# Loading the first part of a weight in two pieces, and asking for the second part after the first piece

**Profile.** One profiled execution on the slowest core, in us unless ns is written; L12 is line 12 of the kernel. 1 busy time (PEld: TensorE's weight loads), 2 busy tenths in 40 slices (PEclk: granted clock), 3 DMA queues, 4 the chain that ended last, 5 costly groups with the idle time before them and its releaser, 6 DMA issues.

```text
span 239.2 us, 2957 instructions
## 1 busy us (share of the span) xinstructions
PE 232.4 (97%) x1135; PEld 100.3 (42%) x1135; DVE 126.9 (53%) x260; ACT 35.2 (15%) x68; POOL 23.3 (10%) x50
## 2 busy tenths in 40 slices
PE   7899999999999999999999999999999999999993
PEld 3334743434442443444343533343344254354441
DVE  0101320200755464394783980985298389579983
ACT  2110003131300400102300104300430000010000
POOL 2101010000002000100020030012001101101000
PEclk9999999999999999999999999999999999999999
DMA  5999999999999999999999999999979986824996
GB/s 198 309 409 418 413 417 421 422 418 419 418 419 423 423 420 422 423 423 425 355 387 427 426 419 427 385 390 322 340 301 374 333 349 264 349 93 197 394 373 263
DMA packets 16576, 88.57 MB, mean 370 GB/s; under 512 B 2290, under 2 KB 5490, under 8 KB 6578
## 3 DMA queue, kind: packets, MB, share of 16 engines
q1 hardware_dynamic: 10514, 58.00, 61.1%
q0 software_dynamic: 4160, 29.62, 29.9%
q10 hardware_dynamic: 1888, 0.75, 1.2%
HBM read 54.82 MB, written 33.55 MB: 369 GB/s over the span
## 4 chain that ended last, share of the span: by engine, by line
PE 91%; DMA 5%; SPq 1%; DVE 0%; issue 0%; DVEq 0%
PE out_ps L710 31%; PE g_ps L650 21%; PE g_ps L710 16%; PE bx_ps L679 12%; DMA m_sb<-WT 5%; PE out_ps L665 3%; PE tok_ps L687 3%; PE out_ps L660 2%; PE tok_ps L725 2%; PE bx_ps L693 1%; SPq L238 1%; PE g_ps L665 0%; DVE x_sb L598 0%; PE g_ps L660 0%; PE tok_ps L733 0%
## 5 line engine op out<-in xcount | busy, mean ns | idle before, releaser
L710 PE MATMUL out_ps<-zt_sb,m_sb 128*128 128x512 f32 x168 | 77.7, 597 | 0.0
L598 DVE SCALAR_TENSOR_TENSOR x_sb<-out_ps,bias_sb,x_sb 128x512 f32<-128x512 f32 x74 | 53.5, 748 | 15.3 <-PE out_ps L710 11.2
L650 PE MATMUL g_ps<-m_sb,a_sb 128*128 128x512 f32 x128 | 57.4, 597 | 1.1 <-DVE a_sb L246 0.9
L710 PEld LDWEIGHTS out_ps<-zt_sb,m_sb 128*128 128x128 f32 x168 | 31.0, 190 | 39.1 <-issue 35.5
L710 PE MATMUL g_ps<-zt_sb,m_sb 128*128 128x512 f32 x86 | 41.9, 599 | 0.0
L650 PEld LDWEIGHTS g_ps<-m_sb,a_sb 128*128 128x128 f32 x128 | 23.5, 190 | 30.0 <-issue 28.2
L598 DVE SCALAR_TENSOR_TENSOR x_sb<-g_ps,bias_sb,x_sb 128x512 f32<-128x512 f32 x37 | 27.2, 748 | 14.0 <-PE g_ps L710 12.2
L679 PE MATMUL bx_ps<-x_sb,b_sb 128*32 128x512 f32 x224 | 26.0, 595 | 0.0
L710 PEld LDWEIGHTS g_ps<-zt_sb,m_sb 128*128 128x128 f32 x86 | 15.7, 190 | 19.3 <-issue 17.6
L386 POOL DMA_DIRECT2D out<-x_sb x24 | 12.8, 534 | 99.7 <-DVE x_sb L598 99.7
L436 ACT ACTIVATE m_sb<-out_ps 128x512 f32<-128x512 f32 x28 | 14.5, 602 | 25.6 <-PE out_ps L665 25.6
(11 more groups left out here) (79 smaller groups left out, 102.4 us busy)
## 6 DMA issues: line engine op xcount, KB each, us to landing
x_sb<-xT SPq DMA_DIRECT2D x28, 1024.0 KB, 14.9
out<-x_sb POOLq DMA_DIRECT2D x24, 1024.0 KB, 9.4
m_sb<-WT SPq DMA_DIRECT2D x16, 1024.0 KB, 12.1
out<-x_sb SPq DMA_DIRECT2D x7, 512.0 KB, 3.0
m_sb<-xT SPq DMA_DIRECT2D x3, 1024.0 KB, 17.6
out<-m_sb POOLq DMA_DIRECT2D x3, 1024.0 KB, 9.4
m_sb<-EgT SPq DMA_DIRECT2D x1, 1088.0 KB, 11.1
be_sb<-BeT SPq DMA_DIRECT2D x1, 1024.0 KB, 13.0
```

Of the source, the lines that this page charges most:

```text
L598: dve.scalar_tensor_tensor(out=x, in0=out_bank[OUT_BANK[n]][:, :], scalar=bias_sb[:, c:c + 1], in1=x, op0=ALU.add, op1=ALU.add).then_inc(o ...
L650: mm = pe.matmul(g_ps[q % 2][:, :], a_sb[:, c, :, :].rearrange("p b r -> p (b r)"), w_ring[:, s, i, :], start=(c == 0), stop=(c == CH - 1))
L710: pe.matmul(out_bank[OUT_BANK[n]][:, :], m_sb[:, b // STRIPS, c // QC, b % STRIPS, (c % QC) * P:(c % QC + 1) * P], zt_sb[:, b % Z_SLOTS, : ...
```

**Old kernel.**

| what | before |
|---|---|
| time, median of 3 runs | 241.41 us |
| the profiled execution's own time | 240.89 us |
| its span in the profile | 239.2 us |
| PE (TensorE) busy | 232.4 us, 97% |
| DVE (VectorE) busy | 126.9 us, 53% |
| ACT (ScalarE) busy | 35.2 us, 15% |
| mean rate of transfers | 370 GB/s |

**Reference program.**

```python
B_req = B[ids]; A_req = A[ids]                        # 8 of 64 adapters
y = einsum('bnr,bor->bno', einsum('bni,bri->bnr', x, B_req), A_req)
result = einsum('bnd,od->bno', y, W_base) + b_base    # W_base 2048 x 2048, f32
probs = softmax(einsum('bnd,ed->bne', y, W_gate))
route_w = ...                                         # the two largest, divided by their sum
h = einsum('bnd,erd->bner', y, A_ffn) * route_w[..., None]
delta = einsum('bner,eor->bno', h, B_ffn)
return x + result + delta
```

**Patch.** The load of part 0 of quarter 0 becomes two transfers: chunks 0 to 2 of the part (768 KB) with the new semaphore `w_piece`, and chunk 3 (256 KB) with `w_loaded[0]`. SyncE waits for `w_piece` before it asks for part 1. The multiplication of part 0 waits for both semaphores.

```diff
+        w_piece = sem("w_piece")
...
-            load_w(0, 0)
+
+            sp.dma_start(w_ring[:, 0, 0:QC - 1, :], WT[0, 0, :, 0:QC - 1, :]).then_inc(w_piece, 16)
+            sp.dma_start(w_ring[:, 0, QC - 1:QC, :], WT[0, 0, :, QC - 1:QC, :]).then_inc(w_loaded[0], 16)
             sp.wait_ge(ids_loaded, 16)
             numbers = load_ids(sp, SP_GATHERS)
             for b, index in numbers:
                 gather_a(sp, b, index, FIRST_HALF, a_first if b == SP_GATHERS[0] else a_loaded)
 
-            sp.wait_ge(w_loaded[0], 16)
+            sp.wait_ge(w_piece, 16)
             load_w(0, 1)
...
             def multiply_w(q, s):
                 if q >= 2 and s == 0:
                     pe.wait_ge(g_ready, q - 1)
+                if q == 0 and s == 0:
+                    pe.wait_ge(w_piece, 16)
                 pe.wait_ge(w_loaded[s], 16 * (q + 1))
```

**Forecast.** The prediction took TensorE to bound the kernel, busy 97% of the span, with transfers binding the start; of a 0.74 us pause it took 0.45 off: 241.41 - 0.45 = 240.96 us, range 240.45 to 241.65 in 8 of 10 cases.

**After the run.** The kernel now needs 2.6% more time.

The changed kernel takes 248.07 us (median of 4 runs, 247.72 to 249.12) against 241.39 us before: 6.68 us slower; the ratio is given as 1.0255 (95% interval 1.0215 to 1.0295), and the quotient of the two medians, 1.0277, lies within that interval. The profiled execution itself took 249.12 us, the slowest of the four, with a span of 247.5 us; so its rows show somewhat more loss (8.3 us of span) than the median run has.

What follows compares the result with a forecast made beforehand.

Steps and rivals of the forecast that it cites:

- The first piece lands 0.9 us sooner.: At the start, W's first piece, three quarters of its first part, was estimated to land at about 5.2 us, 0.9 earlier.
- The hole in the transfers from 7.5 to 8.25 us will be filled, and so the third part of W lands near 15.1 us.: Nearly idle transfers (22 GB/s) for 0.75 us should be filled, W's third part landing near 15.1 us.
- A's later halves are all asked for some 0.9 us sooner; they must come sooner too, or the pause ends at 15.52 us.: A's second halves, copied at 15.09 us for 0.43, must come sooner too, or only 0.34 us is won.
- the pause: TensorE's 0.74 us wait for W's third part, from a load due at 15.12 us to 15.86; what can be won.
- Contention may hold up A's first halves, at worst by 1.3 us.: W's second part may delay TensorE's start at 8.61 us by some 0.2 us; at worst 1.3, starting at 9.9.
- the sum: Whole kernel: 0.45 us taken off 241.41 gives 240.96 us, with some 0.2 us possible delay of TensorE's start considered.
- What is won or lost at the start is carried to the end.: From 15.86 us on, TensorE's nearly unbroken chain carries the 0.45 us won to the end.
- A wait costs its own length.: Before W's third part, TensorE's pause of 0.74 us was counted as 0.74 us that can be won.
- its rival on the slow side: W's second part delays A's first halves by 1.3 us; 0.56 us lost, about 242.0 us; chance of slower 0.18.

**Why the prediction was wrong.**

The prediction was 240.96 us with a range of 240.45 to 241.65; the kernel took 248.07 us. W comes in parts of 1 MB on SyncE's queue; A comes in gathers of 64 KB on three queues, and each engine's later gathers bring the later halves of A, which the third and fourth parts of W need. The main cause: the change let SyncE ask for W's third and fourth parts ahead of ScalarE's last gather of A, and the later halves of A were ready at 21.06 us in place of 15.09. TensorE stood still for 4.81 us and then ran at half its clock for some 5.5 us more. With the third and fourth parts held back until ScalarE had asked, and the second part left as early as the change puts it, A was ready at 14.61 us and the kernel took 242.32 us.

- *The first piece lands 0.9 us sooner.* The direction was right, the size was not: the second part was asked for 0.49 us sooner (5.63 us against 6.12).
- *The hole in the transfers from 7.5 to 8.25 us will be filled, and so the third part of W lands near 15.1 us.* The hole was filled (217 GB/s in that slice in place of 22), but the mean over 5 to 10 us was 311 GB/s before and after. The third part landed at 17.0 us, 1.1 us later than before. The slice that looked empty was not spare capacity here.
- *A's later halves are all asked for some 0.9 us sooner; they must come sooner too, or the pause ends at 15.52 us.* This is the step that failed. Only SyncE's three gathers were asked for sooner (from 6.16 us and not 6.65). ScalarE's wait for the first half of A for batch entry 0, which landed at 7.3 us and not at 6.5, so they were asked for later, from 7.45 to 9.35 us and not from 6.64 to 7.69. The prediction saw that the later halves could bind, but took their landing before the change as the worst case; they came 6 us later. The second part of W asked for sooner, and ScalarE released later, turned the order on the queues round: before, all of ScalarE's gathers were asked for ahead of the third part of W; after, the last of them came behind the third and fourth. In the changed trace the landings alternate: a gather at 15.6 us, the third part of W at 17.0, a gather at 18.3, the fourth part at 19.6, the last gather at 21.0. Each gather of 64 KB came in behind another megabyte.
- *Contention may hold up A's first halves, at worst by 1.3 us.* The contention came, but its price was in another place: the first matmul was late by 0.38 us only (8.99 against 8.61), near the 0.2 us that the sum took for it, while the 0.8 us by which the first half for batch entry 0 was late helped to put ScalarE's later gathers behind W.
- *What is won or lost at the start is carried to the end.* That held: 8.49 us of delay at the step behind these matmuls, 8.3 us at the end of the span.
- *A wait costs its own length.* The prediction's sum and its rival on the slow side had no term for the clock. After the stand of 4.81 us the granted clock was 0.53 from 20 to 25 us and 0.78 from 25 to 30, and the weight loads came 0.86 us apart until about 27 us and 0.43 us apart from then on. With the wait filled by matmuls of zeros, and A just as late, the clock stayed at 1.00 and the kernel took 245.56 us: some 2.2 to 2.5 us of the 6.68 were the clock.

The Trainium skill, "DMA: Bandwidth & Descriptors", section "Queues, rings and completion order", says that a transfer engine takes turns between the queues it has work for and drains a whole packet of descriptors from one before it changes over. The trace agrees with it in kind: gathers on ScalarE's queue and parts of W on SyncE's landed by turns, at 15.6, 17.0, 18.3, 19.6 and 21.0 us. How much was moved in one turn no run shows.

The split has a share of its own. With the two pieces kept and the second part asked for only after both, the kernel took 243.17 us (six runs from 241.3 to 246.59), and its profiled execution of 241.3 us, the fastest of them, showed no late A. Where the slower of these runs lose their time stays open. W itself also came later with two pieces: in the five traces with the split the second part landed at 12.5 to 13.7 us and the third at 16.5 to 17.7, in the three without it at 10.9 to 11.7 and 14.8 to 15.8; what the split does to them no run isolates. With the split taken away and the early ask kept, even earlier (4.59 us), the kernel took 247.6 us: the early ask is enough by itself for the loss. Neither repair was faster than before: with the early ask kept and the gathers put ahead of the third part, by not holding the gathers back or by holding back the third and fourth parts, the kernel took 242.25 and 242.32 us, as the third part of W then held TensorE (until 17.5 and 17.7 us, against 15.86 before).

**What to carry to other kernels.**

Before a large transfer is asked for sooner, list what the other queues ask for in the same few microseconds, and see which small transfers the next large ones will overtake; a small gather behind two further 1 MB loads came 6 us late here, though its own bytes were few. For each of those transfers, look up which wait releases it: the gathers that lost here hang on a first gather that the change itself made 0.8 us later. A wait that a change removes or makes on TensorE should be priced together with the clock behind it (some 2.2 to 2.5 us here, behind a wait of 4.81). Filling an idle slice is worth only what it adds to the mean rate around it: here one slice went from 22 to 217 GB/s, and the mean over the 5 us around it stayed at 311.

**What the runs showed of the hardware that was not expected.**

- Time to landing of ScalarE's last 64 KB gather: 7.3 us before the change, with only the second part of W asked for in front of it (5.4 to 8.1 us in the four kernels of that kind), and 11.6 us after it, with the second, third and fourth in front; the transfers went on meanwhile at 417 GB/s (from 15 to 20 us).
- A stand of TensorE of 4.81 us was followed by matmuls at the 1.2 GHz level from 21.6 to about 27 us; stands of 0.99 us (gathers of A not held back, waiting for the second part of W) and 1.11 us (third and fourth parts held back, waiting for the third) left the granted clock at 1.00 from 10 to 25 us.
- In the four kernels with two pieces in which ScalarE's later gathers waited for the first half of entry 0, issuing these three took 2.15 to 2.75 us, against 1.41 to 1.64 us in the three with one piece. Holding back the third and fourth parts of W did not shorten it (2.75 us); its cause is not known.
